# Row maxima of a cross-attention by four 32-row matmuls at a time, with a ring of four PSUM banks

**Profile.** One profiled execution on the slowest core, in us unless ns is written; L12 is line 12 of the kernel. 1 busy time (PEld: TensorE's weight loads), 2 busy tenths in 40 slices (PEclk: granted clock), 3 DMA queues, 4 the chain that ended last, 5 costly groups with the idle time before them and its releaser, 6 DMA issues.

```text
span 2073.1 us, 57852 instructions
## 1 busy us (share of the span) xinstructions
PE 1970.5 (95%) x24672; PEld 1689.0 (81%) x24672; DVE 1166.7 (56%) x2436; ACT 852.4 (41%) x1595; POOL 595.7 (29%) x563
## 2 busy tenths in 40 slices
PE   6999999999999999999999999999999999999975
PEld 5888888888898878888787898878888787888843
DVE  4545646556565655646656565656646556564522
ACT  3445434344443435434343443434434343443410
POOL 4333223232322323223232332323223232332100
PEclk9999999999999999999999999999999999999977
DMA  6875645544554545645544555544645544555200
GB/s 151 228 184 142 145 120 120 121 119 112 128 136 120 133 102 123 145 120 131 122 118 106 135 126 121 143 97 115 145 120 135 120 119 105 142 119 122 67 6 3
DMA packets 184862, 252.16 MB, mean 122 GB/s; under 512 B 19616, under 2 KB 183840, under 8 KB 184096
## 3 DMA queue, kind: packets, MB, share of 16 engines
q1 hardware_dynamic: 180000, 244.27, 49.3%
q10 hardware_dynamic: 4608, 4.20, 0.7%
HBM read 63.61 MB, written 2.10 MB: 32 GB/s over the span
## 4 chain that ended last, share of the span: by engine, by line
PE 89%; DVE 7%; issue 1%; ACT 1%; DMA 1%; POOL 0%; SPq 0%; DVEq 0%; POOLq 0%; ACTq 0%
PE yz_ps L938 27%; PE x_ps L944 17%; PE yz_ps L970 10%; PE s_ps L987 9%; PE s_ps L988 9%; PE o_ps L1003 9%; PE x_ps L1067 2%; DVE gate L799 2%; PE yz_ps L944 2%; PE x_ps L1085 1%; DVE k_lo L714 1%; DVE k_block L808 1%; DVE maxima L721 1%; PE x_ps L1042 1%; PE x_ps L1080 1%
## 5 line engine op out<-in xcount | busy, mean ns | idle before, releaser
L721 DVE TENSOR_REDUCE maxima<-yz_ps 128x1 f32<-128x384 f32 (+1 forms) x1024 | 554.7, 569 | 225.0 <-PE yz_ps L970 209.7
L580 ACT ACTIVATE probs<-s_ps 128x512 f32<-128x512 f32 (+1 forms) x832 | 481.3, 596 | 383.5 <-PE s_ps L988 339.2
L987 PE MATMUL s_ps<-q_pair,k_pair 128*128 128x256 f32 (+1 forms) x1664 | 447.5, 293 | 0.0
L988 PE MATMUL s_ps<-q_max,k_one 65*128 65x256 f32 (+1 forms) x1664 | 430.1, 283 | 0.0
L970 PE MATMUL yz_ps<-k_hi,q_hi 128*128 128x384 f32 (+1 forms) x1024 | 347.8, 376 | 31.5 <-DVE k_lo L714 29.9
L498 POOL CAST ctx_hi<-ctx_raw 128x768 fp32r<-128x768 f32 (+1 forms) x128 | 109.5, 855 | 863.4 <-PE yz_ps L938 584.2
L987 PEld LDWEIGHTS s_ps<-q_pair,k_pair 128*128 128x128 f32 (+1 forms) x1664 | 310.2, 186 | 11.1 <-issue 9.8
L988 PEld LDWEIGHTS s_ps<-q_max,k_one 65*128 65x128 f32 (+1 forms) x1664 | 309.9, 186 | 7.1 <-issue 4.1
L714 DVE SCALAR_TENSOR_TENSOR k_lo<-yz_ps,bk,k_hi 128x384 fp32r<-128x384 f32 (+1 forms) x256 | 162.5, 635 | 266.1 <-ACT k_hi L592 264.6
L592 ACT ACTIVATE k_hi<-yz_ps,bk 128x384 fp32r<-128x384 f32 (+1 forms) x256 | 152.6, 596 | 358.0 <-PE yz_ps L938 353.8
L500 POOL TENSOR_TENSOR ctx_lo<-ctx_raw,ctx_hi 128x768 fp32r<-128x768 f32 (+1 forms) x128 | 244.2, 1908 | 10.2
(11 more groups left out here) (135 smaller groups left out, 2380.0 us busy)
## 6 DMA issues: line engine op xcount, KB each, us to landing
ctx_raw<-in_ctx_t SPq DMA_DIRECT2D x96, 384.0 KB, 4.4
k_pair<-k_hi SPq DMA_DIRECT2D x192, 192.0 KB, 3.5
k_pair<-k_lo SPq DMA_DIRECT2D x192, 192.0 KB, 4.0
k_one<-k_hi SPq DMA_DIRECT2D x192, 192.0 KB, 3.9
q_pair<-q_hi SPq DMA_DIRECT2D x128, 128.0 KB, 3.0
ctx_raw<-in_ctx_t SPq DMA_DIRECT2D x32, 449.0 KB, 3.6
k_pair<-k_hi SPq DMA_DIRECT2D x64, 224.5 KB, 3.9
k_pair<-k_lo SPq DMA_DIRECT2D x64, 224.5 KB, 4.3
```

Of the source, the lines that this page charges most:

```text
L580: s.activation(probs[n % PROBS][0:r, m * 512:(m + 1) * 512], s_ps[(2 * n + m) % 3][0:r, :], ACT.Exp).then_inc(probs_ready, 1)
L721: v.tensor_reduce(maxima[:, gr, j:j + 1], yz(b - 1, a_(gr, j))[:, 0:real_cols(gr)], AX.X, ALU.max).then_inc(a_reduced, 1)
L987: mm(o, k_pair[:, m, hf, cols], q_pair[c][:, m, hf], start=True, stop=False)
L988: ins = mm(o, k_one[:, m, hf, cols], q_max[c][:, m, hf], start=False, stop=True)
```

**Starting point.**

| | before |
|---|---|
| time, median of 3 runs | 2073.35 us (2068.55 to 2074.42) |
| time of the profiled execution | 2074.82 us |
| its span | 2073.1 us |
| granted PE clock over the span | 0.979 |
| PE busy | 1970.5 us (95%) |
| PE weight loads (PEld) busy | 1689.0 us (81%) |
| DVE busy | 1166.7 us (56%) |
| ACT busy | 852.4 us (41%) |
| GpSimd (POOL) busy | 595.7 us (29%) |
| chain of work that ended last | PE 89%, DVE 7% |
| PE busy from 1300 to 1900 us | 586.30 of 600 us |
| PE busy from 1940 to 2073.1 us | 92.79 of 133.1 us, clock 0.78 |

**Reference program.**

```python
x = x + cross_attention(layernorm(x), ctx, ctx, Wq, bq, Wk, bk, Wv, bv, Wo, bo)  # x 32x64x256, ctx 32x1601x256
x = x + causal_attention(layernorm(x), Wq, Wk, Wv, Wo)
x = x + mixture_of_experts(layernorm(x), w_router, w_gate, w_down)               # 8 experts, top 2

# cross_attention, 16 heads of 16, all float32:
qh = (q @ Wq.T + bq).reshape(b, t, h, d).transpose(0, 2, 1, 3)
kh = (k @ Wk.T + bk).reshape(b, -1, h, d).transpose(0, 2, 1, 3)
vh = (v @ Wv.T + bv).reshape(b, -1, h, d).transpose(0, 2, 1, 3)
attn = softmax(einsum('bhtd,bhsd->bhts', qh, kh) * d ** -0.5, axis=-1)
out = einsum('bhts,bhsd->bhtd', attn, vh)
```

**Change tried.** The matmul of a maximum now takes only the 32 rows of queries and keys that belong to its pair of heads. Four pairs are issued one behind the other, to four row groups of PE and four PSUM banks (a burst); there are 8 bursts in a step. The ring of banks grows from three to four, and the banks of the scores shrink from three to two. P times V is issued in four pieces of 3, 3, 3 and 4 tiles, where it was six; there are five buffers for the probabilities, where there were four. The slots are put in a new order. The two one-hots of the experts become one tensor-tensor operation, and the normalizations read their scale as a tensor.

```diff
 V_RING = 18
-PROBS = 4
+PROBS = 5
 SP = S + 1
...
 SLOTS = [
-    [D0, k_(0, 0), D1, D2, T, k_(0, 1), S0, S1],
-    [S0, a_(0, 0), D0, D1, v_(0), S1, a_(0, 1), D2, T, a_(0, 2)],
-    [S0, D0, a_(0, 3), S1, a_(0, 4), D1, D2, T],
-    [S0, a_(0, 5), a_(0, 6), S1, D0, D1, k_(1, 0), D2, v_(1), T],
-    [S0, pv_(0), a_(0, 7), a_(1, 0), S1, D0, v_(2), k_(1, 1), D1, D2, a_(1, 1), pv_(1), a_(1, 2), a_(1, 3), T],
-    [S0, a_(1, 4), a_(1, 5), D0, D1, S1, D2, v_(3), T],
-    [a_(1, 6), S0, k_(2, 0), D0, D1, S1, D2, k_(2, 1), pv_(2), T],
-    [D0, a_(1, 7), a_(2, 0), v_(4), a_(2, 1), S0, D1, a_(2, 2), D2, S1, v_(5), a_(2, 3), T],
-    [S0, D0, a_(2, 4), k_(3, 0), S1, a_(2, 5), D1, a_(2, 6), D2, pv_(3), NS, a_(2, 7), T],
-    [a_(3, 0), k_(3, 1), v_(6), a_(3, 1), S0, a_(3, 2), D0, D1, D2, S1, a_(3, 3), T, v_(7)],
-    [D0, a_(3, 4), S0, D1, a_(3, 5), D2, NA, S1, a_(3, 6), a_(3, 7), T],
-    [S0, S1, XT, pv_(4), D0, M, D1, D2, T],
-    [Q, D0, D1, D2, S0, S1, T, pv_(5)],
+    [k_(0, 0), D0, S0, D1, D2, T, S1, a_(0, 0)],
+    [D0, S0, k_(0, 1), D1, v_(0), D2, S1, T],
+    [D0, D1, S0, a_(0, 1), S1, D2, T],
+    [D0, v_(1), D1, D2, k_(1, 0), S0, S1, T],
+    [k_(1, 1), D0, S0, D1, v_(2), D2, S1, a_(1, 0), pv_(0), T],
+    [v_(3), S0, a_(1, 1), S1, D0, k_(2, 0), k_(2, 1), D1, D2, T],
+    [NS, D0, S0, D1, S1, D2, T, pv_(1)],
+    [a_(2, 0), v_(4), D0, D1, D2, v_(5), S0, S1, a_(2, 1), T],
+    [D0, S0, D1, k_(3, 0), S1, pv_(2), D2, T],
+    [D0, D1, a_(3, 0), v_(6), k_(3, 1), S0, v_(7), NA, D2, S1, T],
+    [D0, S0, a_(3, 1), D1, D2, S1, T],
+    [S0, S1, XT, D0, M, D1, D2, T],
+    [D0, S0, Q, D1, S1, pv_(3), D2, T],
 ]
-PV_TILES = [(0, 1), (2, 3), (4, 5), (6, 7), (8, 9), (10, 11, 12)]
-CUTS = {t: [] for t in range(TILES)} | {3: [(1, 2), (1, 3)], 6: [(2, 0)], 11: [(2, 1)]}
-RSTD_SLOT = 9
-YZ_RING = 3
+PV_TILES = [(0, 1, 2), (3, 4, 5), (6, 7, 8), (9, 10, 11, 12)]
+CUTS = {t: [] for t in range(TILES)} | {3: [(1, 2)], 4: [(1, 3)], 6: [(2, 0)], 9: [(2, 1)]}
+RSTD_SLOT = 8
+YZ_RING = 4
 PREP = [it for slot in SLOTS for it in slot if it[0] in ("K", "A", "V", "M")]
-YZ_USES = [(b, it) for b in range(-2, B) for slot in SLOTS for it in slot
-           if it in PREP and -1 <= b < B - 1 or it == XT and b < B - 2]
+YZ_USES = [(b, it, n) for b in range(-2, B) for slot in SLOTS for it in slot
+           if it in PREP and -1 <= b < B - 1 or it == XT and b < B - 2
+           for n in range(4 if it[0] == "A" else 1)]
 YZ_AT = {use: n for n, use in enumerate(YZ_USES)}
...
          "lmax", "esum", "erec", "gates", "top8", "topi", "topf",
-         "oh0", "oh1", "mask", "keep", "msum", "kept", "gk", "gsum", "geps", "grec", "comb",
+         "oh", "mask", "keep", "msum", "kept", "gk", "gsum", "geps", "grec", "comb",
          "den", "sig0", "sig1", "sig2", "sig3", "y0", "y1", "y2", "y3", "y4", "y5", "y6", "y7"]
-T_SLOT = dict(zip(T_PE, [0, 1, 2, 3, 4, 5, 6, 7, 9, 10, 11, 12, 13, 14, 15, 17, 18, 21, 23, 24, 25]))
-PUT_OFF = {"xbo": ("o_turned", 1, 0), "xn2": ("cross_out", 1, 0), "p": ("s1", 1, 1), "ssum": ("p_turned0", 2,
-           2), "xn3": ("self_out", 1, 1), "gates": ("router", 1, 0), "sig0": ("hidden", 1, 1), "sig1":
-           ("hidden", 2, 0), "sig2": ("hidden", 2, 1), "sig3": ("hidden", 2, 2), "hid": ("hidden", 2, 2)}
+T_SLOT = dict(zip(T_PE, [0, 1, 2, 3, 4, 5, 6, 7, 9, 10, 11, 12, 13, 14, 15, 17, 18, 22, 23, 24, 25]))
+PUT_OFF = {"xbo": ("o_turned", 1, 1), "xn2": ("cross_out", 1, 1), "p": ("s1", 1, 2), "ssum": ("p_turned0", 2,
+           2), "xn3": ("self_out", 1, 2), "gates": ("router", 1, 2), "sig0": ("hidden", 1, 1), "sig1":
+           ("hidden", 2, 2), "sig2": ("hidden", 3, 0), "sig3": ("hidden", 3, 0), "hid": ("hidden", 3, 2)}
...
-        s_ps = [ctx.enter_context(nc.psum_tensor(f"s_ps{n}", [P, 512], F32)) for n in range(3)]
+        s_ps = [ctx.enter_context(nc.psum_tensor(f"s_ps{n}", [P, 512], F32)) for n in range(2)]
         o_ps = ctx.enter_context(nc.psum_tensor("o_ps", [P, 512], F32))
...
                     act.wait_ge(pv_done, n - PROBS + 1)
-                s.activation(probs[n % PROBS][0:r, m * 512:(m + 1) * 512], s_ps[(2 * n + m) % 3][0:r, :],
+                s.activation(probs[n % PROBS][0:r, m * 512:(m + 1) * 512], s_ps[m][0:r, :],
                              ACT.Exp).then_inc(probs_ready, 1)
...
-            def a_part(b, c, gr, j):
-                dve.wait_ge(a_filled, b * A_USES + 8 * gr + j + 1)
-                v.tensor_reduce(maxima[:, gr, j:j + 1], yz(b - 1, a_(gr, j))[:, 0:real_cols(gr)], AX.X,
-                                ALU.max).then_inc(a_reduced, 1)
+            def a_part(b, gr, m):
+                for n in range(4):
+                    j = 4 * m + n
+                    dve.wait_ge(a_filled, b * A_USES + 8 * gr + j + 1)
+                    v.tensor_reduce(maxima[:, gr, j:j + 1], yz(b - 1, a_(gr, m), n)[:, 0:real_cols(gr)], AX.X,
+                                    ALU.max).then_inc(a_reduced, 1)
...
                     tail_wait(dve, "pool", "rstd" + k, p)
-                    done(v.tensor_scalar(xn[:], x[:], t_mv[:, 0:1], t_mv[:, 3:4], ALU.subtract, ALU.mult),
-                         "xn" + k)
+                    done(v.scalar_tensor_tensor(out=xn[:], in0=x[:], scalar=t_mv[:, 0:1],
+                                                in1=t_mv[:, 3:4].to_broadcast([P, C]), op0=ALU.subtract,
+                                                op1=ALU.mult), "xn" + k)
                 elif n == "ssum":
...
                     done(v.tensor_copy(gate[:, 3, :], top_i[:]), "topf")
-                    for k in range(TOPK):
-                        done(v.tensor_scalar(gate[:, 4 + k, :], iota8[:], gate[:, 3, k:k + 1], None,
-                                             ALU.is_equal), f"oh{k}")
+                    done(v.tensor_tensor(gate[:, 4:4 + TOPK, :], bcast(iota8[:], [P, TOPK, E], 1),
+                                         bcast(gate[:, 3, 0:TOPK], [P, TOPK, E], 2), ALU.is_equal), "oh")
                     done(v.tensor_tensor(gate[:, 6, :], gate[:, 4, :], gate[:, 5, :], ALU.add), "mask")
...
                 ins.then_inc(v_filled, 1)
-            def a_part(b, gr, j):
-                if gr == 0 and j == 0:
+            def a_part(b, gr, m):
+                if gr == 0 and m == 0:
                     pe.wait_ge(q_cut_step, b * 4 + 2)
-                if j % 4 == 0:
-                    pe.wait_ge(k_hi_made, b * 8 + gr * 2 + j // 4 + 1)
-                n, m = cols_of(gr), j // 4
-                mm(yz(b - 1, a_(gr, j))[:, 0:n], q_hi[:, m, (j % 4) * P:(j % 4 + 1) * P],
-                   k_hi[gr % 2][:, m, 0:n], start=True, stop=True).then_inc(a_filled, 1)
+                pe.wait_ge(k_hi_made, b * 8 + gr * 2 + m + 1)
+                for j in range(4):
+                    yz_free(b - 1, a_(gr, m), j)
+                n = cols_of(gr)
+                for j in range(4):
+                    rows = slice(32 * j, 32 * j + 32)
+                    mm(yz(b - 1, a_(gr, m), j)[:, 0:n], q_hi[rows, m, j * P:(j + 1) * P],
+                       k_hi[gr % 2][rows, m, 0:n], start=True, stop=True).then_inc(a_filled, 1)
             def scores(b, c, t, m):
...
                     if t == GROUP_TILES[group_of(t)][0]:
                         pe.wait_ge(k_in[group_of(t)], b * K_MOVES + K_MOVES)
-                if half >= 3:
-                    pe.wait_ge(probs_ready, half - 2)
+                if half >= 2:
+                    pe.wait_ge(probs_ready, half - 1)
                 cols = slice(t * P, t * P + r)
                 for hf in range(2):
-                    o = s_ps[half % 3][0:r, hf * HB * TQ:(hf + 1) * HB * TQ]
+                    o = s_ps[m][0:r, hf * HB * TQ:(hf + 1) * HB * TQ]
                     mm(o, k_pair[:, m, hf, cols], q_pair[c][:, m, hf], start=True, stop=False)
                     ins = mm(o, k_one[:, m, hf, cols], q_max[c][:, m, hf], start=False, stop=True)
```

More of the change, by code:

```diff
@@ L282, in build, with yz @@
         N_CONST, N_SPLIT, N_WEIGHTS, N_TAIL_WEIGHTS = 15, 4, 7, 11
-        def yz(step, it):
-            return yz_ps[YZ_AT[step, it] % YZ_RING]
+        def yz(step, it, n=0):
+            return yz_ps[YZ_AT[step, it, n] % YZ_RING]
         block = ctx.enter_context(nc.Block())
@@ L740, in norm_apply @@
                 dve.wait_ge(q_rstd, b + 1)
-                v.tensor_scalar(xq[:], xq[:], xq_mv[:, 0:1], xq_mv[:, 3:4], ALU.subtract,
-                                ALU.mult).then_inc(q_norm_step, 1)
+                v.scalar_tensor_tensor(out=xq[:], in0=xq[:], scalar=xq_mv[:, 0:1],
+                                       in1=xq_mv[:, 3:4].to_broadcast([TQ, C]), op0=ALU.subtract,
+                                       op1=ALU.mult).then_inc(q_norm_step, 1)
             def xt_part(b):
@@ L874, in step @@
                     elif it[0] == "A" and prep:
-                        a_part(b + 1, 1 - c, it[1], it[2])
-                        if it == a_(GROUPS - 1, 7):
+                        a_part(b + 1, it[1], it[2])
+                        if it == a_(GROUPS - 1, 1):
```

(9 more changed lines are left out.)

**Predicted.** TensorE, busy 95% of the span, was taken to bound the kernel. Savings of 85 + 13 + 25 less 25 of new waits, about 98 us, gave 1975 us, range 1905 to 2030.

**Outcome.** Change in run time: +1.2%.

The changed kernel takes 2095.76 us (median of 4 runs, 2093.85 to 2104.9) where the kernel before takes 2072.68 us: a ratio of 1.0123, with a 95% interval of 1.0089 to 1.0157. It is slower by about 23 us. The profiled execution has a span of 2092.4 us, 19.3 us more than before.

A forecast was written before the change was run, and what follows sets the result against it.

The forecast's parts named there:

- Row groups run side by side: Maxima matmuls: four on separate row groups run side by side, as P times V's column groups do, 16 ns each.
- the forecast's strongest way to the other side: Maxima: row groups not side by side, burst 0.7 us plus 0.2 of change, kernel near 2120 us; slower in all 0.08.
- 85 us saved by bursts: Maxima: a burst costs about 0.4 us where four matmuls cost 0.7 to 0.75; 0.33 us times 256 bursts.
- 13 us from two P times V pieces fewer: P times V: two pieces fewer in a step save 0.2 us each, 13 us in all.
- 25 us back from the wait for a bank: Maxima: of 30 us waited for a bank, most should go with four banks, 25 us.
- 25 us of new waits for reductions: V pieces right behind bursts (slots 7, 9): 1.4 us in 31 steps, 43 us less what was hidden, say 25.
- VectorE's small operations are off the path: One-hots and normalizations run on VectorE, off the path; no size given.

**Why the prediction was wrong.**

The prediction was 1975 us, 98 us faster; measured were 2095.76 us, 23 us slower than before. Of the 98 us less work forecast for TensorE (85 from the bursts, 13 from P times V) 64 us came. Its waits were forecast to cancel (25 us back, 25 us new), but its idle time grew by 83 us: that is the part that failed most.

The main cause: with bursts (four 32-row matmuls of the maxima, issued one behind the other), TensorE works 64 us less (busy 1970.5 to 1906.4 us) and stands 83 us longer (idle 102.6 to 186.0 us), because a burst takes all four banks of the PSUM ring at once and the next key or value piece needs one of them back. Key and value pieces waited 56.0 us in all for VectorE's reductions of a burst, a wait that TensorE's list in the kernel before does not hold. It is shown by one run: with one piece of scores put between burst and values in two of the 13 slots, and nothing else altered, the wait fell to 12.7 us and the kernel took 2071.86 us, as fast as before. With reductions of only 64 columns, which leave out most keys, the changed kernel took 2021.69 us, 74 us less; that points the same way, but the same alteration took 44 us off the kernel before, so only some 30 us of it speak for the bursts, with one run of each.

Point by point:

- **Row groups run side by side: right.** The four matmuls of a burst start 3 to 4 ns apart and take 0.45 us from the first start to the last end; each alone is in the profile for 0.44 us. This also answers the forecast's strongest way to the other side, which had them run one after the other: the kernel did end slower, but not by that. The Trainium skill, TensorE: Matmul & The Clock Gate, Part 3, says that such tiles start about 4 ns apart; the trace agrees, with its 3 to 4 ns.
- **85 us saved by bursts: right in kind, too large.** A burst was priced at 0.4 us with the changes of shape in it, 0.2 us for them; between scores it takes 0.38 us and 0.19 us for the steps in and out, 0.57 us, so 0.13 us are saved there and not 0.33. The mis-sized term is, as far as the starts tell, the price of the change: it lies not only in the two steps, for the next piece starts 0.38 us behind the burst, though the four run side by side and one 128-row matmul costs 0.175 us. With 128 rows put back and all else as changed, TensorE was busy 66.9 us longer, so that is the saving in busy time. In the time of the kernel it was worth 7.5 us (2103.28 against 2095.76), which the runs do not separate from nothing, because the waits grew with it: a value piece behind a burst starts 1.17 us after the burst with 128 rows and 1.15 us with 32.
- **13 us from two P times V pieces fewer: right in busy time.** TensorE's busy time there fell from 226.0 to 212.7 us. Like the rest it lies in the 64 us that TensorE works less; no run shows what it is worth in the time of the kernel.
- **25 us back from the wait for a bank: wrong.** A ring of four was taken for more room. But a burst needs all four, the bank of the piece just ahead of it included: the maxima's wait for the low part of the keys is 22.7 us where it was 29.9, and the wait for ScalarE's copies of the values rose from 1.0 to 13.2 us, so nothing came back.
- **25 us of new waits for reductions: the step that failed most.** The forecast saw the place (values right behind a burst, 0.7 us twice in a step, 43 us) and then took off "what was hidden" without a row for it. Nothing was hidden: 56.0 us were waited where 25 were forecast, 46.0 us by the values and 10.0 us by the keys, which were not in the sum.
- **VectorE's small operations are off the path: wrong for the normalization.** TensorE waits 20.7 us for it, where it was 6.7 us. With the old form of the operation put back the kernel took 2097.1 us and TensorE still waited 18.6 us for it, so the new form is not the reason. The operation takes 950 ns where it now runs, while GpSimd casts the context (1050.19 to 1051.14 us in one step, the cast from 1050.04 to 1050.87); the one of sixteen without a cast beside it takes 486 ns. What its wait alone cost was not tried.
- **Not thought of: the start.** The first 279 us, where the first steps have no scores or no tail to fill the gaps, lost 11.2 us, more than half of the 19.3 us between the profiled executions. With scores put between burst and values the start stayed at 278.2 us; that kernel is level with the one before because its steady stretch is 16.4 us shorter. With reductions of 64 columns in both kernels the starts are equal, 267.1 and 267.2 us. These are single executions, and no run altered the start alone.

With 128 rows in the new order, busy time was as before and the kernel took 31 us more: that is the price of the bursts, the ring, the order and the smaller parts, together. Of these only the place of two score pieces and the form of the normalizations were tried by themselves. Two score banks seem to matter little: scores waited 1.0 us in all for ScalarE in the changed kernel's list of waits. What the burst's own waits for all banks cost, 36 us by the trace (22.7 and 13.2), no run took away.

The Trainium skill, TensorEngine Tiling (Array Packing), Performance Considerations, says that after faster matmuls by tiling the emptying of PSUM may become the bottleneck. Here it did so as a matter of order more than of rate: VectorE is busy only 54% of the span.

**What to carry to other kernels.**

Before counting a saving on the busiest engine, write down which buffer the next piece in its order needs and when that buffer comes free: a burst that fills the whole ring must have work behind it that needs none of the ring, for as long as the first bank takes to be drained (here 0.45 us for the matmul, 0.57 us for the reduction and the signals between). A faster producer ahead of such a wait gained nothing here, it only waited longer (the next piece started 1.15 us behind the burst where it had started 1.17). If a wait is found in the order, price it in full unless a row shows what hides it.

**What the runs showed of the hardware.**

- TensorE pays about 0.1 us on the way into a matmul shape of 32 rows and 0.1 us on the way out (0.21 and 0.22 us between starts, where 0.12 us is usual). From neighbour to neighbour, between scores, four matmuls of 384 columns side by side took 0.81 us, and one behind the other over all 128 rows 0.95 us: a gain of 0.14 us. The Trainium skill, TensorEngine Tiling (Array Packing), Key Properties, says that a change of the tiling mode drains TensorE; the trace agrees with these longer steps.
- Busy time of TensorE can hold waits: with short reductions the kernel before was busy 20.7 us less at the same work. An estimate from its rows (0.28 us in the profile, 0.12 us from start to start) is that a wait of up to 0.16 us does not show as idle.
- An operation of VectorE from SBUF took about twice its time when GpSimd cast the context at the same moment: 950 against 477 ns in one form, 817 against 405 ns in the other, and 486 and 411 ns for the one of sixteen at the same place without a cast. The Trainium skill, SBUF — State Buffer, SBUF: two separate sides, says that VectorE and GpSimd share a pair of ports that one of them holds for a whole instruction; the durations agree with it in kind.
